# Unread matrix products between the value tiles of cross attention, and key chunks on every fourth tick

### What does this kernel compute?

```python
def _L0_xattn_ref(x, y, wq, bq, wk, bk, wv, bv, wo, bo):   # x 1x1024x128, y 1x6404x96
    q, k, v = x @ wq.T + bq, y @ wk.T + bk, y @ wv.T + bv   # 16 heads of 8
    ...
    score = jnp.einsum('bhqd,bhkd->bhqk', q, k) * scale
    attn = jax.nn.softmax(score, axis=-1)
    out = jnp.einsum('bhqk,bhkd->bhqd', attn, v)
    return out.transpose(0, 2, 1, 3).reshape(B, SQ, E) @ wo.T + bo

x = _layernorm(x + _L0_attn_ref(x, ...))
x = _layernorm(x + _L0_xattn_ref(x, ctx_768, ...))
...
```

### What was edited?

A helper issues a given number of bf16 products of 128x128 by 128x512 into the third PSUM bank, which nothing reads at that time. After each tick and value tile of the loop it is called for two products (even ticks) or one (odd ticks), and for nine at ticks 7 and 11: 94 products in all. A chunk of keys is projected at ticks 1, 5, 9, 13, 17 and 21 in place of 1, 6, 11, 16, 21 and 26.

```diff
+        def unread(count):
+
+            for _ in range(count):
+                nc.tensor.matmul(S[2], m.identb[:], x.first[:, 0, :], start=True, stop=True)
+
         def value_tile(t):
 ...
             next_tick()
             if n < KT:
                 value_tile(n)
-            if n % 5 == 1 and EARLY_KEYS + n // 5 < NC:
-                keys.project(pe, EARLY_KEYS + n // 5)
+            unread(9 if n in (7, 11) else 2 - n % 2)
+            if n % 4 == 1 and EARLY_KEYS + n // 4 < NC:
+                keys.project(pe, EARLY_KEYS + n // 4)
         for n in range(AHEAD):
             next_tick()
```

### What does the profiler show before the change?

The page is one execution under the profiler, slowest core; times in us unless marked ns, Lnnn a source line. Parts: engine busy times, 40 slices in busy tenths (PEclk is TensorE's granted clock), DMA queues, the critical chain, the costliest instruction groups (busy, mean ns, idle before and its releaser), DMA issues. The chain is left out here.

```text
span 1749.2 us, 33421 instructions
## 1 busy us (share of the span) xinstructions
PE 1648.5 (94%) x13206; PEld 533.2 (30%) x13206; DVE 1486.4 (85%) x1791; ACT 1218.6 (70%) x2136; POOL 277.8 (16%) x250
## 2 busy tenths in 40 slices
PE   6989999999999999999999997999979999998698
PEld 3342222222222222222222223334533333332343
DVE  6789999999999999999999956696577887875645
ACT  3318999999999999999999997664254333343422
POOL 2310000000000000000000020701625444455000
PEclk9658999999999999999999998999989999999799
DMA  4204111020020110200230002111100000000010
GB/s 104 26 6 51 14 16 16 2 30 2 2 30 2 19 13 1 31 2 1 31 86 2 2 1 86 36 37 50 49 1 1 1 1 1 1 22 0 7 36 25
DMA packets 23718, 36.79 MB, mean 21 GB/s; under 512 B 6509, under 2 KB 18383, under 8 KB 22784
## 3 DMA queue, kind: packets, MB, share of 16 engines
q1 hardware_dynamic: 23560, 34.65, 10.4%
HBM read 22.55 MB, written 0.52 MB: 13 GB/s over the span
## 5 line engine op out<-in xcount | busy, mean ns | idle before, releaser
L1275 DVE TENSOR_REDUCE at_mx_sb<-ps 128x2 f32<-128x992 f32 (+1 forms) x832 | 922.0, 1180 | 18.1 <-PE ps L1071 15.7
L1260 ACT ACTIVATE ca_prob_sb<-ps 128x512 f32<-128x512 f32 x1632 | 883.4, 599 | 33.5 <-PE ps L1113 21.6
L1128 PE MATMUL ps<-ca_prob_sb,ca_vs_sb 128*32 128x256 f32 (+1 forms) x6320 | 526.8, 399 | 11.1 <-ACT ca_ao_sb L1212 7.3
L1071 PE MATMUL ps<-ca_ks_sb,ca_qs_sb 48*128 48x496 bf16 (+1 forms) x1664 | 322.7, 385 | 4.8 <-DVE at_mx_sb L1275 3.7
L1113 PE MATMUL ps<-ca_qs_sb,ca_ks_sb 50*128 50x512 bf16 x1632 | 315.7, 388 | 0.0
L1128 PEld LDWEIGHTS ps<-ca_prob_sb,ca_vs_sb 128*32 128x32 f32 x6320 | 127.2, 108 | 338.4 <-ACT ca_prob_sb L1260 177.0
L2678 ACT ACTIVATE vl_prob_sb<-ps 128x1024 f32<-128x1024 f32 x104 | 104.7, 1007 | 176.3 <-PE ps L2563 170.3
L1113 PEld LDWEIGHTS ps<-ca_qs_sb,ca_ks_sb 50*128 50x128 bf16 x1632 | 76.8, 93 | 327.4 <-ACT ca_prob_sb L1260 314.1
L2795 POOL TENSOR_TENSOR vl_total_sb<-vl_total_sb,vl_prob_sb 128x512 f32<-128x512 f32 x96 | 135.2, 1408 | 131.3 <-ACT vl_prob_sb L2678 128.1
L2690 DVE TENSOR_REDUCE vl_mx_sb<-ps 128x2 f32<-128x1024 f32 (+1 forms) x112 | 125.6, 1140 | 24.4 <-PE ps L2541 23.7
L1349 POOL CAST at_hl_sb<-at_top_sb 128x8 bf16<-128x8 f32 x16 | 3.0, 189 | 892.3 <-DVE at_top_sb L1282 892.3
(11 more groups left out here) (510 smaller groups left out, 1395.9 us busy)
## 6 DMA issues: line engine op xcount, KB each, us to landing
ca_ks_sb<-im_work_sb SPq DMA_DIRECT2D x14, 306.0 KB
mi_weights_sb<-m_w SPq DMA_DIRECT2D x16, 256.0 KB, 3.1
ca_ks_sb<-im_work_sb SPq DMA_DIRECT2D x14, 204.0 KB
im_work_sb<-ctx_T SPq DMA_DIRECT2D x1, 2401.5 KB, 13.4
mi_even_sb<-c_even SPq DMA_DIRECT2D x1, 2048.0 KB, 9.5
mi_anchors_sb<-c_odd SPq DMA_DIRECT2D x1, 2048.0 KB, 7.8
mi_anchors_sb<-c_odd_back SPq DMA_DIRECT2D x1, 2048.0 KB, 8.0
ca_ao_sb<-ctx_rows SPq DMA_DIRECT2D x3, 576.0 KB, 11.6
```

What stands on the lines that cost most here:

```text
L1071: ins = nc.tensor.matmul(A[s % 2][:, h, 0:width], x.qs[64 * h:64 * h + SPLIT_ROWS, g, hf * HALF + qt * P:hf * HALF + (qt + 1) * P], x.ks[g ...
L1128: ins = nc.tensor.matmul(PV[32 * k:32 * k + 32, cols], vs[:, v:v + 32], x.prob[:, (n0 + 2 * (t % 2) + h) % PROBS, cols], start=t < 2 and p ...
L1260: nc.scalar.activation(x.prob[:, n % PROBS, :], score_bank(u, e), ACT.Exp, scale=scale).then_inc(probs, 1)
L1275: nc.vector.tensor_reduce(mx[:, u % 2].rearrange("p (h t) c -> p h t c", h=2)[:, :, qt, c:c + 1], A[s % 2][:, :, 0:width], AX.X, ALU.max). ...
```

### What were the times without the change?

| | us |
|---|---|
| median of 3 runs | 1755.08 (1749.84 to 1759.27) |
| the profiled execution, its own time | 1750.99 |
| its span in the profile | 1749.2 |
| TensorE busy in the span | 1648.5 (94%) |
| VectorE busy | 1486.4 (85%) |
| ScalarE busy | 1218.6 (70%) |
| GpSimd busy | 277.8 (16%) |

### What happened to the run time?

The edit saved 0.64% of the run time.

The changed kernel takes 1743.91 us (median of 5 runs, 1740.05 to 1745.95), the kernel before beside it 1754.86 us (1749.84 to 1759.27): a ratio of 0.9936, 95% interval 0.9915 to 0.9957, or about 11 us. On another occasion the same two kernels took 1743.82 and 1756.03 us, a ratio of 0.9933 (0.9908 to 0.9957). The profiled execution of the changed kernel took 1743.91 us with a span of 1742.1 us.

What follows compares the result with a forecast made beforehand. TensorE at half clock was taken to bound cross attention's opening loop; at full clock TensorE, then VectorE, would. The loop's 7.7 us and 1 us behind it, taken as 8.6 us, gave 1746.5 us, range 1738 to 1770.

Steps and rivals of the forecast that it cites:

- The clock would hold: Cross attention's opening loop: unread products fill TensorE's waits, so its clock stays full; a tick takes 1.09 us of TensorE.
- The sum of the loop: Tick 2 to tick 51 of cross attention's opening loop: 63.1 us in place of 70.8, 7.7 us less.
- The first twenty ticks, bound by TensorE: Ticks 2 to 21 of the loop: 20 x 0.74 + 46 x 0.23 + 5 x 1.05 = 30.6 us.
- The ticks after them, bound by VectorE: The loop's 29 ticks after tick 21: VectorE's reduction sets the pace, 29 x 1.12 = 32.5 us.
- The microsecond that was counted behind the loop: Behind the loop some matmuls meet a faster clock; 1 us counted, as the clock probably falls anyway in TensorE's waits.
- The two gains: 7.7 us less in the loop and 1 us behind it, taken off together as 8.6 us.
- The role of the earlier chunks: In the loop: they end two waits of TensorE for ScalarE's value rows, which lie inside the 70.8 us.
- All gained time reaches the end: All units after the loop follow in series, so the 8.6 us reach the kernel's end: 1746.5 us.
- the slower way that the prediction named: Clock falls in the loop's last 30 ticks, 45 unread products cost 0.46 us each: near 1775 us; slower by over 0.5%: 0.20.

### Why was the prediction right, and where its sizes were off?

The main cause is TensorE's clock in the opening loop of cross attention. Before the change it fell to 0.50 behind tick 6, after two waits for VectorE of 0.30 and 0.29 us:

```profile
57.56 0.38 PE L1071 MATMUL ps<-ca_ks_sb,ca_qs_sb 48*128 48x496 bf16 x2 [0.30 <-DVE at_mx_sb L1275]
...
58.66 0.38 PE L1071 MATMUL ps<-ca_ks_sb,ca_qs_sb 48*128 48x496 bf16 x2 [0.29 <-DVE at_mx_sb L1275]
...
60.95 0.59 PE L1071 MATMUL ps<-ca_ks_sb,ca_qs_sb 48*128 48x496 bf16 x2
```

From there on a tick took 1.25 us. With the unread products and the earlier chunks the clock is at 1.00 throughout, a tick takes 1.06 us of TensorE, VectorE's reduction of 1.09 us sets the pace in the last thirty ticks, and the loop takes 63.1 us in place of 73.8. That is 10.7 us, and the kernel became 11 us faster (1754.86 to 1743.91).

The clock would hold: right. The 93 unread products fill the short waits of TensorE for VectorE. With the two blocks of nine kept and the others left out, the clock fell for good after waits of 0.16 and 0.29 us and the loop took 68.4 us; without any unread product it took 71.8 us. The Trainium skill, "TensorE: Matmul & The Clock Gate", section "A second HAM failure mode: psum-queue depth-cycling", says that small idle times between groups of matmuls, if frequent, let the clock swing between its two levels. The traces agree: with the blocks alone the clock fell, came back and fell again, and the waits ahead of the last fall were no longer than 0.29 us. That it is the filled waits which hold the clock is argued, not shown: with unread products at every tick it also held through single waits of 1.18 us (the old places of the chunks) and of 1.54 and 2.00 us (without the blocks of nine).

The sum of the loop: the mechanism was right, the sizes were too careful. From tick 2 to tick 51 the prediction had 63.1 us; it measured 60.1 us (54.65 to 114.72). The first twenty ticks, bound by TensorE, were put at 30.6 us and took 28.7 us. Most of that is the chunks of keys, counted at 1.05 us each or 5.25 us: one adds 0.85 us to its tick (1.81 us, 57.93 to 59.74, against 0.96 us, 55.81 to 56.77), the last and smaller one 0.64 us, together 4.0 us. A tick with its unread products takes 1.06 us, not 1.09: a value tile followed by an unread product costs 0.33 us (54.96 to 55.29) where 0.42 us had been counted, but two unread products cost 0.52 us (55.29 to 55.81) where 0.46 us had been counted. The ticks after them, bound by VectorE, were put at 32.5 us and took 31.4 us: a reduction takes 1.09 us, not 1.12.

The microsecond that was counted behind the loop for products at a faster clock: not there. The clock falls in the waits that follow (TensorE busy 1.72 of 4.00 us, mean clock 0.67), and the next unit starts at half clock as before: from tick 51 to its first product of scores 7.35 us pass, and 7.24 us before the change. So the forecast of 1746.5 us came near the 1743.91 us partly by luck: a loop put 3.0 us too long and a microsecond that isn't there ran against each other. The two gains, 7.7 and 1 us, also add up to 8.7 us, not to the 8.6 us that the prediction took off.

The role of the earlier chunks: underrated. The prediction saw only that they end two waits for ScalarE's value rows, already inside the sum. Without any unread product they shorten the loop by 2.0 us. But with the unread products and the old places of the chunks those waits are 1.18 and 1.78 us long, the clock fell in the second in the traced execution, the unread products became a burden at half clock, and the loop took 84.9 us. Five of the ten timed executions of that kernel took 1748.0 to 1752.2 us beside 1758.3 us for the kernel before, the other five 1760.8 us and more, and on the whole there was no gain (ratio 1.0007). So the unread products bring the gain reliably only together with the earlier chunks. The traced execution is also the slower way that the prediction named, a fall of the clock during the last ticks: 1766.7 us where it had said about 1775.

All gained time reaches the end: right in the medians, 11 us of 10.7. In the traced executions the second stage, a later stage of the decoder, gave 3.4 us back where its products met half clock. Both traces of the full change show it at the same products; why is open. It may not come in every execution: two of the nine timed ones took 1740.05 and 1740.23 us, and the kernel before was traced only in a quick one. No trace shows either case.

### What carries over to other kernels?

Where a stage runs at half clock with TensorE listed as busy, look at the moment at which the clock fell: waits of a few tenths of a microsecond in every round may be what ended it (0.30 and 0.29 us here), and products that nobody reads can hold it if their full-clock cost fits beside the engine that should set the pace (here 1.06 us beside 1.09 us). First end the longer waits of the same stretch, because the filling products cost double and stand on the critical path once the clock falls. Time such a change over several executions, for whether the clock falls can differ from one to the next.

### What did the runs show of the hardware that I had not expected?

Being listed as busy did not bring TensorE back to full clock in this loop. With the earlier chunks and no unread products it was busy 59.38 of 60.00 us at clock 0.50, and with the unread products and the old places of the chunks 42.00 of 42.00 us, and the clock stayed. It came back at the end of a block of nine unread products that ran at half clock (4.05 us, the next tick at 0.41 us), and, without the blocks, near the end of a stretch of ten microseconds that held two chunks of keys beside the unread products. What brings it back stays open.

The same wait is not the same fall. Without the blocks of nine, the clock fell in one trace after a wait of 1.53 us at the first splitting of the queries, and in another trace of the same kernel it held after 1.54 us there.
